# A fused AdaLN block on eight cores: the order of the start-up and of the first three tiles

## The chip, the cores and the metric

The kernel runs on the 8 cores of one Trainium2 chip, each core on its own two of the 16 sequences, with no traffic between cores. A core has five engines with a queue of instructions each: TensorE (PE, matmuls into PSUM), VectorE (DVE), ScalarE (ACT), GpSimd (POOL) and SyncE (SP). SP, ACT and POOL also start DMAs; 16 DMA engines of the core carry them all. Each engine runs its own queue strictly in order and waits on semaphores for the others. The metric is the device time in microseconds (us) of the slowest core.

## The reference, cut to what matters

```python
mod = (silu(c) @ wmod).reshape(16, 6, 1, -1)        # sa, ca, ga, sb, cb, gb; ga, gb kept at least 0.25 from 0
h = layernorm(x) * (1 + ca) + sa
x = x + ga * attn(h)
h = layernorm(x) * (1 + cb) + sb
x = x + gb * ffn(h)

def attn(h):
    x1 = ifft(fft(h) * filt(D)).real                # D: one number, from token 0 of sequence 0
    bits = (x1 @ W_el + b_el > 0);  corrected = golay_correct(bits)
    return x1 + corrected @ W_le + b_le

def ffn(h):
    r = clip(layernorm(h) @ RW.T + rb, -10, 10);  phi, idx = top_k(softplus(r), 8)
    S = phi.sum();  Z = phi / (S + 1e-6) * tanh(S)
    dyn = ((h @ unit_rows(U).T) * Z) @ unit_rows(V) * gamma      # over the chosen 8
    return gelu(h @ W1.T) @ W2.T + dyn
```

## The kernel before

**Tiles.** A core's 4096 tokens are 16 tiles of 256 tokens (two halves g of 128). Each engine's program is written out by hand as a Python function (`tensor_program`, `vector_program`, `scalar_program`, `gpsimd_program`, `sync_program`); the order of its lines is the order on the engine. Tiles 2 to 15 run through one loop, in which the FFN of tile t is interleaved with the filter of tile t+1 and the norm of tile t+2. Before it stand `pe_setup`, `v_setup`, `a_setup` (the modulation, the filter's tables, tile 0's filter) and `pe_pair`, `v_pair`, `a_pair` (the FFN of tiles 0 and 1 together and tile 2's filter). `pe_third` is the loop's pass for t = 2.

**The modulation** `wmod` (24 MB) is streamed as 24 units of 1 MB (`wmod_load` on SP, `pe_unit` on PE), four units a row of modulation. Units go through six buffers that lie in the memory of the W1 weights (`wm_st` in `w1t`), so load i waits until unit i-6 is used, and a W1 load waits for the units whose buffer it takes (`w1_load(q)`, q of 2 and more). `a_row` takes a finished row out of PSUM, `pe_bcast` and `a_bcast` spread it over 128 partitions. Rows 3 and 4 (units 12 to 19) are needed for tile 0's second norm; units 20 to 23 give the last row, the gate gb.

**The filter.** The FFT filter is applied as matmuls with Hankel matrices. Their 6 KB of generating data are written to DRAM (`ext_scr`) and read back by two DMAs on ACT's queue with overlapping rows (`cabst`, `nnst`: the Hankel copies); `pe_tables` turns them into the tables. For tile n, `v_uv` modulates the transposed norm (`h1t`, with the columns `sacol`) and forms sums and differences `uv`; `pe_lat`, `v_bits`, `pe_syn`, `v_syn`, `pe_ws`, `v_corr` form and correct the 24 bits; `pe_conv(n, g)` convolves half g; `a_qcopy` and `v_x2` add the result to x. `v_h2apply`/`v_h2half` make the second norm, which reaches `h2t` by a PE transpose (tiles 0 and 1) or over DRAM.

**The FFN.** `pe_pw1`/`a_pgelu` (tiles 0, 1) and `pe_w1`/`a_gelu` are the first product and its gelu, in 16 groups a tile through two PSUM banks; `pe_sub`, `pe_sub3`, `v_sub` the second product of tiles 0 and 1 in four rounds j over W2 slots that POOL loads (`w2_cast_load`) and SP stores as bf16 for later (`w2_store`); `pe_w2` that of the others. `pe_route` gives router logits and h·U, `v_clip`, `a_route`, `v_top`, `v_z` the chosen 8 and their factors; ACT's gelus stand behind the tanh of `a_route` on its queue.

**Router, U and V once.** The router weights (`wgc`) are scaled on ACT (`a_prep_wg`), their column means taken off (`pe_prep_mean`, `v_prep_mean`), a constant row formed (`pe_prep_router`). The norms of U's columns: ACT squares eight blocks (`a_prep_usq`), PE sums them with eight float32 matmuls (`pe_prep_usq`), then `v_prep_unorm`, `a_prep_unorm`, `v_prep_scale`. V's norms are squares on ACT with a sum (`a_vsq`), then `v_prep_vscale`.

The functions that the change touches, with the line numbers of the profile:

## Time and profile before

| | |
|---|---|
| three runs | 1497.52, 1478.12, 1313.08 us (median 1478.12) |
| profiled execution | 1314.06 us |
| its slowest core | 1313.0 us span (cores 1303.0 to 1313.0) |
| granted TensorE clock, mean of that core | 0.970 |
| PE busy | 1219.5 us, 93% |
| DVE / ACT busy | 919.9 us / 360.6 us |
| DMA of that core | 244.11 MB, mean 186 GB/s |

The rows further down are from the profiled execution, which stands beside the fastest of the three runs. All times in them are microseconds from the start of the span. The share of busy time is a mean over stages: the first 400 us (start-up and tiles 0 to 2) hold most of PE's idle time. In a row of a timeline the bracket at the end is the idle time of the engine just before, and what ended it.

### The profile page before, as it was taken

To read this page: it belongs to the slowest core of one execution; us is meant where nothing else is said; L and a number is where in the kernel's file an instruction comes from. 1 tells how busy PE (TensorE), PEld (TensorE's weight loads), DVE (VectorE), ACT (ScalarE), POOL (GpSimd) and SP (SyncE) were. 2 spreads that over 40 slices of the span, in tenths; PEclk is the share of its full clock that TensorE was granted. 3 is DMA by queue.
4 is the path that set the end of the run, shared out by engine and by line. 5 is a ranking of instruction groups with operands and counts; after the bars stand their busy time and mean duration, and the time that the engine had idled before them with its cause. 6 is when DMAs were issued, how large, how long until landed. Compare 5 with 4: busy or idle time off the path is not lost.

```text
span 1313.0 us, 23366 instructions; the slowest of 8 cores (1303.0 to 1313.0 us)
## 1 busy us (share of the span) xinstructions
PE 1219.5 (93%) x8005; PEld 755.1 (58%) x8005; DVE 919.9 (70%) x2048; ACT 360.6 (27%) x551; POOL 50.6 (4%) x98
## 2 busy tenths in 40 slices
...
GB/s 278 330 186 188 230 123 215 113 145 200 145 141 184 185 171 187 194 178 199 185 208 201 210 155 247 161 186 169 186 191 180 200 184 185 177 209 131 201 123 158
DMA packets 114439, 244.11 MB, mean 186 GB/s; under 512 B 27555, under 2 KB 58167, under 8 KB 112914
## 3 DMA queue, kind: packets, MB, share of 16 engines
...
q14 instruction: 51, 0.42, 0.1%
HBM read 219.94 MB, written 42.54 MB: 200 GB/s over the span
## 4 chain that ended last, share of the span: by engine, by line
PE 70%; DVE 13%; DMA 6%; DVEq 5%; issue 3%; ACT 1%; SPq 1%; ACTq 0%
PE ps L878 25%; PE ps L891 21%; PE ps L606 4%; PE ps L636 3%; PE ps L864 3%; PE ps L861 3%; DMA w1t<-wmod 3%; PE ps L915 2%; PE ps L839 2%; DMA h1t<-xt_scr 1%; PE ps L811 1%; DMA h2k<-ext_scr 1%; PE ps L835 1%; DVE h1t L1133 1%; DVE tmp L1175 1%
## 5 line engine op out<-in xcount | busy, mean ns | idle before, releaser
L878 PE MATMUL ps<-h2t,w1t 128*128 128x256 bf16 x3584 | 402.4, 273 | 1.3 <-ACT hid L1733 1.3
L891 PE MATMUL ps<-w2r,hid 128*128 128x512 bf16 x1760 | 391.0, 379 | 0.0
L878 PEld LDWEIGHTS ps<-h2t,w1t 128*128 128x128 bf16 x3584 | 351.1, 98 | 49.1 <-issue 1.5
L891 PEld LDWEIGHTS ps<-w2r,hid 128*128 128x128 bf16 x1760 | 172.2, 98 | 201.4
L1733 ACT ACTIVATE hid<-ps 128x512 bf16<-128x512 f32 x224 | 133.7, 597 | 371.2 <-PE ps L878 371.2
L861 PE MATMUL ps<-wgc,h2t 128*128 128x512 bf16 x256 | 62.1, 387 | 5.1 <-ACT h2t L1611 5.1
L774 PE MATMUL ps<-w1t,sil 128*4 128x256 f32 x384 | 38.2, 548 | 27.6 <-DMA w1t<-wmod 27.6
L864 PE MATMUL ps<-ut,h2t 128*128 128x512 bf16 x256 | 60.6, 379 | 0.0
L606 PE MATMUL ps<-h2t,w1t 128*128 128x256 bf16 x512 | 57.7, 273 | 3.0 <-ACT h2t L1602 3.0
L1716 ACT ACTIVATE hls<-ps 128x512 f32<-128x512 f32 x32 | 19.1, 597 | 145.6 <-PE ps L864 142.1
L1611 ACT ACTIVATE h2t<-h2k 128x1024 bf16<-128x1024 bf16 x28 | 29.5, 1052 | 101.7 <-DMA h2k<-ht_scr 101.7
L606 PEld LDWEIGHTS ps<-h2t,w1t 128*128 128x128 bf16 x512 | 49.7, 98 | 10.4 <-issue 3.7
L1164 DVE TENSOR_TENSOR tmp<-ps,bsb 128x256 f32<-128x256 f32 x32 | 13.6, 425 | 59.0 <-ACT bsb L1708 56.1
L1133 DVE TENSOR_SCALAR h1t<-h1t,sacol 128x256 bf16<-128x256 bf16 x128 | 34.2, 342 | 25.0 <-DMA h1t<-xt_scr 24.1
L1476 ACT ACT_TABLE_LOAD x38 | 48.8, 1283 | 10.1 <-issue 5.9
...
L1079 DVE BATCH_NORM_STATS2 st<-xs 128x6 f32<-128x512 f32 x64 | 39.6, 680 | 16.3 <-DMA xs<-x 13.5
L1708 ACT ACTIVATE bsb<-ps 128x256 f32<-128x256 f32 x32 | 12.3, 384 | 137.9 <-PE ps L840 137.9
L1221 DVE SCALAR_TENSOR_TENSOR rsb<-ps,rst,cnrb 128x512 f32<-128x512 f32 x32 | 24.0, 750 | 36.4 <-PE ps L861 34.4
L915 PE MATMUL ps<-vg,zt 128*128 128x512 bf16 x208 | 47.0, 379 | 0.0
L861 PEld LDWEIGHTS ps<-wgc,h2t 128*128 128x128 bf16 x256 | 25.2, 99 | 36.6 <-issue 7.6
L864 PEld LDWEIGHTS ps<-ut,h2t 128*128 128x128 bf16 x256 | 25.2, 98 | 30.6 <-issue 0.7
...
## 6 DMA issues: line engine op xcount, KB each, us to landing
w2r<-w2bf_scr SPq DMA_DIRECT2D x224, 512.0 KB, 4.9
...
xs<-x POOLq DMA_DIRECT2D x32, 512.0 KB, 4.9
out<-xs POOLq DMA_DIRECT2D x30, 512.0 KB, 3.1
...
w2r<-W2T POOLq DMA_DIRECT2D x16, 512.0 KB, 11.1
w2bf_scr<-w2r SPq DMA_DIRECT2D x16, 512.0 KB, 10.0
...
```

What stands on the lines that cost most here:

```text
L606: mm = pe.matmul(psap[:, 2 + m % 2, T * j:T * (j + 1)], w1t[:, grp, c, o:o + 128], h2t[:, tile, c, :], start=(c == 0), stop=(c == 7))
L636: mm = pe.matmul(bS[tile][g], hid_of[tile][w][:, 4 * (i % 2) + c, 128 * g:128 * (g + 1)], w2v[:, k % 4, c, :], start=(i == 0 and c == 0), ...
L774: mm = pe.matmul(psap[32 * q:32 * q + 4, 4 + 2 * (piece % 2), 0:256], sil[:, 2 * u + j, :], wm_st[i % 6][:, E * j + 256 * q:E * j + 256 * ...
L861: mm = pe.matmul(b0, h2t[:, n % 2, c, tg], wgc[:, c, :], start=(c == 0), stop=(c == 7))
L864: mm = pe.matmul(b1, h2t[:, n % 2, c, tg], ut[:, c, :], start=(c == 0), stop=(c == 7))
L878: mm = pe.matmul(psap[:, 2 + p % 2, T * j:T * (j + 1)], w1t[:, grp, c, o:o + 128], h2t[:, t % 2, c, :], start=(c == 0), stop=(c == 7))
L891: mm = pe.matmul(bout[g][i % 2], hid[:, w % 2, 4 * (i // 2) + c, 128 * g:128 * (g + 1)], w2v[:, k % 4, c, :], start=(w == 0 and i < 2 and ...
L915: mm = pe.matmul(bout[g][h], zt[:, k, 128 * g:128 * (g + 1)], vg[:, k, 512 * h:512 * (h + 1)], start=False, stop=(k == 3))
L1079: v.bn_stats(st6[:, g, h, :], src(g)[:, 512 * h:512 * (h + 1)])
L1133: v.tensor_scalar(h1t[:, :, c, :], h1t[:, :, c, :], sacol[:, 8 + c, b:b + 1], sacol[:, c, b:b + 1], ALU.mult, ALU.add)
L1476: act.add_instruction(mybir.InstLoadActFuncSet(name=nc.get_next_instruction_name(), act_func_set_id=set_id, ins=[], outs=[]))
L1733: act.activation(hid[:, (p // 4) % 2, 2 * (p % 4):2 * (p % 4) + 2, :].rearrange("p a b -> p (a b)"), psap[:, 2 + p % 2, :], AF.Gelu).then_ ...
```

## The change

Only the order and the means of the first 400 us or so change; the loop from t = 3 on is the same. Part by part:

- **SP** waits for both Hankel copies before it issues the loads of units 15 to 19. It also waits for the last W2 load into buffer 3 before the stores of slots 12 to 15.
- **POOL** issues W1's first load and then the router weights, and W1's loads 1 to 3 behind them (before: four W1 loads, then the router weights). The load of W2 slot 10 comes behind that of V.
- **PE in `pe_setup`**: unit 15 goes behind the tables and the syndrome matmul, unit 16 behind `pe_ws(0)`, and `pe_conv(0, 1)` ahead of units 18 and 19.
- **ACT modulates tile 1's transposed norm** as it takes it out of PSUM (`a_h1mod`, 16 activations), and `v_uv(1)` leaves its eight DVE instructions out.
- **`pe_pair`**: the router's constant row goes between `pe_syn(1)` and `pe_ws(1)`; the mean between groups 6 and 7 of tile 0. Tile 1's second norm is kept in `xnb` (before `h2k`), and DVE takes the statistics of both second norms behind it.
- **Norms of U**: 32 bf16 matmuls of 128 columns give the diagonal blocks of U's Gram matrix (`pe_prep_gram`), DVE keeps the diagonals (`v_prep_diag`), one float32 matmul sums them (`pe_prep_usq`). ACT's eight squares are gone.
- **V's squares on ACT** are packed two by two between fewer gelus; ACT waits for V two groups later.
- **t = 2**: `v_norm1(3)` goes ahead of the last `v_sub`, `v_uv(3)` ahead of `v_z(2)`, PE's transposes of tile 3 one group earlier, the syndrome steps between halves of `pe_w2(2, 0)`, and both convolutions ahead of `pe_w2(2, 1)`.

```diff
@@ sync_program
-        for i in range(15, 17):
-            wmod_load(sp, i)
-        for i in range(17, 20):
+        sp.wait_ge(S["cabst_d"], 16)
+        sp.wait_ge(S["nnst_d"], 16)
+        for i in range(15, 20):
             wmod_load(sp, i)
...
+        sp.wait_ge(S["w2c3"], 64)
         for s in range(12, 16):
             w2_store(sp, s)
@@ gpsimd_program
-        for q in range(4):
-            w1_load(pool, q)
+        w1_load(pool, 0)
         pool.wait_ge(S["sacol_mm"], 1)
         pool.wait_ge(S["dvec_c"], 1)
         pool.dma_start(out=wgc.ap().rearrange("p c j -> p (c j)"), in_=rwh[:]).then_inc(S["rw_d"], 16)
+        for q in range(1, 4):
+            w1_load(pool, q)
@@ pe_pair
         pe_lat(pe, 1)
         pe_syn(pe, 1)
+        pe_prep_router(pe)
         pe_ws(pe, 1)
...
-        for p in range(1, 8):
+        for p in range(1, 7):
             pe_pw1(pe, 0, p)
-        pe_prep_router(pe)
-        pe_prep_usq(pe)
+        pe_prep_mean(pe)
+        pe_pw1(pe, 0, 7)
         pe_h2(pe, 1, 0, 0)
         pe_h2(pe, 1, 0, 1)
-        for p in range(5):
+        pe_pw1(pe, 1, 0)
+        pe_pw1(pe, 1, 1)
+        pe_prep_gram(pe)
+        for p in range(2, 6):
             pe_pw1(pe, 1, p)
-        pe_prep_mean(pe)
-        pe_pw1(pe, 1, 5)
+        pe_prep_usq(pe)
         pe_h1(pe, 2, 0)
@@ pe_setup
-        pe_unit(pe, 15)
         pe.wait_ge(S["sacol_c"], 1)
         pe_tables(pe)
         pe_lat(pe, 0)
+        pe_syn(pe, 0)
+        pe_unit(pe, 15)
+        pe_ws(pe, 0)
         pe_unit(pe, 16)
-        pe_syn(pe, 0)
-        pe_ws(pe, 0)
-        pe_unit(pe, 17)
         pe_conv(pe, 0, 0)
         pe_h1(pe, 1, (5, 7))
+        pe_unit(pe, 17)
+        pe_conv(pe, 0, 1)
         pe_unit(pe, 18)
...
         pe_unit(pe, 19)
-        pe_conv(pe, 0, 1)
@@
+    def pe_prep_gram(pe):
+        pe.wait_ge(S["ut_d"], 16)
+        for j in range(4):
+            cols = slice(128 * j, 128 * (j + 1))
+            for c in range(8):
+                mm = pe.matmul(bS[0][1][:, cols], ut[:, c, cols], ut[:, c, cols], start=(c == 0), stop=(c == 7))
+        mm.then_inc(S["gram_mm"], 1)
+
     def pe_prep_usq(pe):
-        for c in range(8):
-            pe.wait_ge(S["usq"], c + 1)
-            pe.matmul(bS[0][1], onef[:], rsb[:, c % 2, :], start=(c == 0), stop=(c == 7)).then_inc(S["usq_mm"], 1)
+        pe.wait_ge(S["diag_c"], 1)
+        pe.matmul(bS[0][1], onef[:], rsb[:, 0, :], start=True, stop=True).then_inc(S["usq_mm"], 1)
@@ v_pair
         v_x2(v, 1, 0)
-        v_h2stats(v, 0)
         v_x2(v, 1, 1)
...
         v_h2apply(v, 1, 1)
+        v_h2stats(v, 0)
         v_h2stats(v, 1)
+        v_prep_diag(v)
+        v_prep_mean(v)
         v_prep_unorm(v)
         v_norm1(v, 2)
-        v_prep_mean(v)
         v_gate(v, 5, "gate_gb")
...
         v_clip(v, 2, 1)
+        v_norm1(v, 3)
         v_sub(v, 3, (0,))
         v_top(v, 2)
-        v_norm1(v, 3)
@@ a_pair
+        act.wait_ge(S["sub_c"], 8)
+        a_pgelu(act, 0, 12)
+        a_pgelu(act, 1, 12)
         act.wait_ge(S["v_d"], 16)
-        act.wait_ge(S["sub_c"], 8)
-        for p in range(12, 16):
-            a_pgelu(act, 0, p)
-            a_vsq(act, p - 12, 0)
-            a_pgelu(act, 1, p)
-            a_vsq(act, p - 12, 1)
+        for k in range(2):
+            a_vsq(act, k, 0)
+            a_vsq(act, k, 1)
+            a_pgelu(act, k, 13)
+        for k in range(2, 4):
+            a_vsq(act, k, 0)
+            a_vsq(act, k, 1)
+            a_pgelu(act, k - 2, 14)
+        a_pgelu(act, 0, 15)
+        a_pgelu(act, 1, 15)
```

Three places in the engines' queues. Line numbers behind the change are some lines higher. First PE between the tables and tile 0's convolutions; `ps<-w1t,sil` is one unit of the modulation, `ps<-uv,mwel` is `pe_lat`, `ps<-corr,ht_sb` `pe_syn`, `ps<-syn,ones` `pe_ws`, the four rows from `ps<-cab,uv` a `pe_conv`, and `ps<-ut,i` the first half of a broadcast. Before:

```order
L811 MATMUL ps<-uv,mwel 128x256 x8
L774 MATMUL ps<-w1t,sil 4x256 x8
L816 MATMUL ps<-corr,ht_sb 128x256
L820 MATMUL ps<-syn,ones 128x256
L774 MATMUL ps<-w1t,sil 4x256 x8
L835 MATMUL ps<-cab,uv 128x256 x4
...
L669 MATMUL ps<-idb,xnb 128x128 x16
L774 MATMUL ps<-w1t,sil 4x256 x8
L764 MATMUL ps<-ut,i 128x512
L765 MATMUL ps<-ut,i 128x512
L774 MATMUL ps<-w1t,sil 4x256 x8
L835 MATMUL ps<-cab,uv 128x256 x4
```

PE there with the change:

```order
L822 MATMUL ps<-uv,mwel 128x256 x8
L827 MATMUL ps<-corr,ht_sb 128x256
L778 MATMUL ps<-w1t,sil 4x256 x8
L831 MATMUL ps<-syn,ones 128x256
L778 MATMUL ps<-w1t,sil 4x256 x8
L846 MATMUL ps<-cab,uv 128x256 x4
...
L673 MATMUL ps<-idb,xnb 128x128 x16
L778 MATMUL ps<-w1t,sil 4x256 x8
L846 MATMUL ps<-cab,uv 128x256 x4
```

Unit 15 moved from ahead of the tables to behind `pe_syn(0)`, unit 16 ahead of the first convolution, unit 17 ahead of the second; units 18 and 19 follow.

Second, PE from tile 0's first product to the last units; `ps<-rsb,onef` is `pe_prep_usq`, `ps<-ut` the Gram blocks, `ps<-idb,xnb` under L669/L673 the transposes of tile 2 (`pe_h1(2)`). Before:

```order
L606 MATMUL ps<-h2t,w1t 128x256 x112
L786 MATMUL ps<-wgc,lnbc 128x512 x8
L787 MATMUL ps<-hls,onef 128x512
L799 MATMUL ps<-rsb,onef 128x512 x8
L678 MATMUL ps<-idb,h2k 128x128 x16
L606 MATMUL ps<-h2t,w1t 128x256 x80
L793 MATMUL ps<-wgc,oneb 128x512 x8
L606 MATMUL ps<-h2t,w1t 128x256 x16
L669 MATMUL ps<-idb,xnb 128x128 x16
L774 MATMUL ps<-w1t,sil 4x256 x32
```

PE there with the change:

```order
L610 MATMUL ps<-h2t,w1t 128x256 x96
L797 MATMUL ps<-wgc,oneb 128x512 x8
L610 MATMUL ps<-h2t,w1t 128x256 x16
L682 MATMUL ps<-idb,xnb 128x128 x16
L610 MATMUL ps<-h2t,w1t 128x256 x32
L805 MATMUL ps<-ut 128x128 x32
L610 MATMUL ps<-h2t,w1t 128x256 x64
L810 MATMUL ps<-rsb,onef 128x512
L673 MATMUL ps<-idb,xnb 128x128 x16
L778 MATMUL ps<-w1t,sil 4x256 x32
```

The sum of the squares now stands right ahead of tile 2's transposes; before, 112 matmuls and more stood between them.

Third, DVE at the same place; `rsb<-ps` is `v_prep_unorm`, which waits for that sum, and `st<-xs` the first instruction of `v_norm1(2)`, which makes the `xnb` that tile 2's transposes read. Before:

```order
L1183 BN_STATS st<-h2k 128x6 x4
L1089 BN_AGGR mv<-st 128x2 x2
L1455 TENSOR_SCALAR rsb<-ps 128x512
L1079 BN_STATS st<-xs 128x6 x4
L1089 BN_AGGR mv<-st 128x2 x2
```

DVE there with the change:

```order
L1198 BN_STATS st<-h2k 128x6 x4
L1101 BN_AGGR mv<-st 128x2 x2
L1198 BN_STATS st<-xnb 128x6 x4
L1101 BN_AGGR mv<-st 128x2 x2
L1472 TENSOR_TENSOR rsb<-ps,idb 128x128 x4
L1465 TENSOR_TENSOR wgc<-wgc,hls 128x512 x8
L1477 TENSOR_SCALAR rsb<-ps 128x512
L1091 BN_STATS st<-xs 128x6 x4
```

`v_norm1(2)` still stands behind `v_prep_unorm`, with the diagonals and the mean now ahead of both.

## Rows read from the trace of the kernel before

**Rows 1.** The chain in order of time: start us, us, what.

```profile
64.94 14.59 DMA h2k<-ext_scr
```

**Rows 2.** Timeline of PE, 79 to 112 us: start us, us, instruction, idle before.

```profile
79.66 0.36 PE L743 MATMUL ps<-zk,h2k 128*128 128x24 bf16 x8 [9.10 <-DMA h2k<-ext_scr]
...
98.73 0.61 PE L835 MATMUL ps<-cab,uv 128*128 128x256 bf16 x4
...
111.11 1.87 PE L811 MATMUL ps<-uv,mwel 128*128 128x256 bf16 x8 [5.39 <-DVE uv L1143]
```

**Rows 3.** DMA queues (packets, MB, share): 46:66, 68:80, 82:96, then 116:128 twice.

```profile
q1 hardware_dynamic: 1406, 5.42, 83.6%
...
q10 hardware_dynamic: 416, 0.43, 30.8%
...
q0 software_dynamic: 287, 2.10, 90.8%
...
q0 software_dynamic: 214, 1.50, 75.4%
q1 hardware_dynamic: 186, 0.76, 23.6%
```

**Rows 4.** DMA issues, KB each, median us to landing: whole span, then 100:135.

```profile
h2k<-ht_scr SPq DMA_DIRECT2D x112, 64.0 KB, 3.8
...
xs<-x POOLq DMA_DIRECT2D x2, 512.0 KB, 23.0
```

**Rows 5.** Timeline of DVE, 101 to 111 us.

```profile
101.33 0.42 DVE L1164 TENSOR_TENSOR tmp<-ps,bsb 128x256 f32<-128x256 f32 x1 [1.75 <-ACT bsb L1708]
...
106.14 2.14 DVE L1133 TENSOR_SCALAR h1t<-h1t,sacol 128x256 bf16<-128x256 bf16 x8
...
110.29 0.42 DVE L1143 TENSOR_TENSOR uv<-h1t 128x512 bf16<-128x512 bf16 x1
```

**Rows 6.** Timeline of PE, 117 to 177 us.

```profile
117.71 0.37 PE L820 MATMUL ps<-syn,ones 128*128 128x256 bf16 x1 [3.55 <-DVE syn L1152]
...
142.04 1.89 PE L786 MATMUL ps<-wgc,lnbc 128*128 128x512 bf16 x8
...
144.91 7.89 PE L799 MATMUL ps<-rsb,onef 128*128 128x512 f32 x16
...
155.42 8.89 PE L606 MATMUL ps<-h2t,w1t 128*128 128x256 bf16 x80 [1.73 <-ACT h2t L1602]
...
168.61 3.64 PE L774 MATMUL ps<-w1t,sil 128*4 128x256 f32 x64
...
176.17 0.59 PE L636 MATMUL ps<-w2r,hid 128*128 128x512 bf16 x2 [0.32 <-ACT bcg L1630]
```

**Rows 7.** Timeline of DVE, 148 to 161 us.

```profile
148.11 1.28 DVE L1045 SCALAR_TENSOR_TENSOR h2k<-tmp,rst,bcg 128x1024 bf16<-128x1024 f32 x1
...
152.91 0.69 DVE L1455 TENSOR_SCALAR rsb<-ps 128x512 f32<-128x512 f32 x1 [0.60 <-PE ps L799]
...
159.38 1.53 DVE L1109 TENSOR_SCALAR xnb<-xs,mv,rst 128x1024 bf16<-128x1024 f32 x2
```

**Rows 8.** Timeline of PE, 200 to 260 us.

```profile
200.88 0.59 PE L636 MATMUL ps<-w2r,hid 128*128 128x512 bf16 x2 [1.81 <-DVE tmp L1033]
...
259.80 0.59 PE L636 MATMUL ps<-w2r,hid 128*128 128x512 bf16 x2 [2.11 <-ACT ps L1589]
```

**Rows 9.** Windows: us, busy time and count by engine, PEclk, DMA share, GB/s.

```profile
262.00:264.00 2.00, 2.00 (x7) 0.62 (x5) 1.84 (x5) 0.00 (x0) 0.00 (x0) 0.50 0.33 127
```

**Rows 10.** Timeline of DVE, 276 to 314 us.

```profile
276.48 0.69 DVE L1033 TENSOR_TENSOR tmp<-ps,bcg 128x512 f32<-128x512 f32 x1 [1.74 <-PE ps L648]
...
313.13 2.47 DVE L1079 BATCH_NORM_STATS2 st<-xs 128x6 f32<-128x512 f32 x4
```

**Rows 11.** Timeline of POOL: the second load of tile 3's x.

```profile
300.38 0.53 POOL L432 DMA_DIRECT2D xs<-x  x1 [1.15 <-DMA out<-xs]
```

**Rows 12.** Its DMA, in the view of the tile xs.

```profile
DMA to landing us min/median/max: 5.0/5.0/5.0
```

More of the change, by code:

```diff
@@ L411, in gpsimd_program @@
         pool.dma_start(out=gambc, in_=AP(gamh, 0, [[0, 128], [1, E]])).then_inc(S["gam_d"], 16)
-        w2_cast_load(pool, 10)
         pool.wait_ge(S["w2_free"], 8)
         pool.dma_start(out=vg.ap().rearrange("p k d -> p (k d)"), in_=vh[:]).then_inc(S["v_d"], 16)
-        for s in range(11, 16):
+        for s in range(10, 16):
             w2_cast_load(pool, s)
@@ L499, in pe_third @@
         pe_w1(pe, 2, 2)
-        pe_w1(pe, 2, 3)
         pe_h1(pe, 3, 0)
-        for p in range(4, 8):
+        for p in range(3, 8):
             pe_w1(pe, 2, p)
-        pe_w2(pe, 2, 0)
         pe_lat(pe, 3)
+        pe_w2(pe, 2, 0, (0, 2))
+        pe_syn(pe, 3)
+        pe_w2(pe, 2, 0, (2, 4))
+        pe_ws(pe, 3)
         pe_w1(pe, 2, 8)
-        pe_syn(pe, 3)
         pe_w1(pe, 2, 9)
-        pe_ws(pe, 3)
+        pe_conv(pe, 3, 0)
         pe_w1(pe, 2, 10)
         pe_w1(pe, 2, 11)
-        pe_conv(pe, 3, 0)
+        pe_conv(pe, 3, 1)
         pe_w2(pe, 2, 1)
-        pe_conv(pe, 3, 1)
     def pe_pair(pe):
@@ L882, in pe_w2 @@
     def pe_w2(pe, t, w, part=(0, 4)):
-        if w == 0:
+        if w == 0 and part[0] == 0:
             pe.wait_ge(S["x3m_c"], 2 * t)
@@ L925, in vector_program @@
                 v.drain()
+                v_uv(v, n)
                 v_z(v, t)
-                v_uv(v, n)
                 v_bits(v, n)
@@ L1040, in v_h2apply @@
         if n:
[L1041 removed]
+            v.wait_ge(S["h1_mm"], 4)
         v.drain()
@@ L1131, in v_uv @@
                 v.wait_ge(S[f"h1t{g}"], 64 * (t - 3))
-        for c in range(8):
-            v.tensor_scalar(h1t[:, :, c, :], h1t[:, :, c, :], sacol[:, 8 + c, b:b + 1], sacol[:, c, b:b + 1],
-                            ALU.mult, ALU.add)
-        v.drain()
+        if t != 1:
+            for c in range(8):
+                v.tensor_scalar(h1t[:, :, c, :], h1t[:, :, c, :], sacol[:, 8 + c, b:b + 1], sacol[:, c, b:b + 1],
+                                ALU.mult, ALU.add)
+            v.drain()
         if t:
@@ L1451, in v_prep_mean, with v_prep_diag @@
         op.then_inc(S["wgc_c"], 1)
+    def v_prep_diag(v):
+        v.wait_ge(S["gram_mm"], 1)
+        for j in range(4):
+            cols = slice(128 * j, 128 * (j + 1))
+            op = v.tensor_tensor(rsb[:, 0, cols], bS[0][1][:, cols], idb[:], ALU.mult)
+        op.then_inc(S["diag_c"], 1)
     def v_prep_unorm(v):
-        v.wait_ge(S["usq_mm"], 8)
+        v.wait_ge(S["usq_mm"], 1)
         v.tensor_scalar(rsb[:, 0, :], bS[0][1], 1e-12, None, ALU.max).then_inc(S["un_v"], 1)
@@ L1485, in scalar_program @@
                 a_gelu(act, t, p)
-                if t == 2 and p == 3:
+                if t == 2 and p == 2:
                     a_h1(act, 3, 0)
@@ L1492, in scalar_program @@
                 a_gelu(act, t, p)
+                if t == 2 and p == 9:
+                    a_qcopy(act, n, 0)
+            if t == 2:
+                a_qcopy(act, n, 1)
             a_zt(act, t)
-            if t == 2:
-                a_qcopy(act, n, 0)
-                a_qcopy(act, n, 1)
             for p in range(12, 16):
@@ L1598, in a_h1, with a_h1mod @@
                            tpb[bank[g] if t == 1 else bank + g].rearrange("p c (a j) -> p a c j", a=4), AF.Copy).then_inc(S["h1_c"], 1)
+    def a_h1mod(act, t, bank):
+        b = 1 + t // TPB
+        for g in range(2):
+            act.wait_ge(S["h1_mm"], 2 * t + g + 1)
+            act.wait_ge(S["uv_c"], t)
+            for c in range(8):
+                op = act.activation(h1t[:, 4 * g:4 * (g + 1), c, :],
+                                    tpb[bank[g]][:, c, :].rearrange("p (a j) -> p a j", a=4), AF.Identity,
+                                    bias=sacol[:, c, b:b + 1], scale=sacol[:, 8 + c, b:b + 1])
+            op.then_inc(S["h1_c"], 1)
     def a_h2(act, t, bank, g):
```

45 lines of the change are left out of this document (18 added, 27 removed).

## The prediction, made before the changed kernel ran

> **What bounds the kernel now.** PE is busy 93% of the span, and the loop from t = 3 on isn't touched, so only the first 400 us can move, where PE waits. I read the chain in order of time first, then PE's timeline for its idle brackets, then the DMA queues there. The chain hangs from 64.94 on one transfer, a Hankel copy of 14.59 us [rows 1]; PE stands 9.10 us for it and starts the tables at 79.66 [rows 2]. The next long stand is 5.39 us ahead of `pe_lat(1)` at 111.11, which waits for DVE [rows 2]. I call that start L1 and the start of the first W2 round, 176.17 [rows 6], S; S - L1 is 65.1 us. From L1 to S PE is nearly full. The sum is made in three stretches: to L1, from L1 to S, and behind S. The DMA engines are what the first stretch is short of: from 68 to 80 the copies had 30.8% of them, 82 to 96 W1's casting loads 90.8% [rows 3].
>
> **To L1: the copies gain, the held units lose.** The copies alone: 416 packets took 30.8% of 12 us on 16 engines, 3.7 us [rows 3]. Issued at 64.94 with the units' queue run dry, and with 1.4 us to the first packet (an estimate: the 3.8 us of a 64 KB reload [rows 4] less its transfer and landing), they land at about 70.0, 9.7 us earlier than 79.66. Bounds: 68.7 (3.8 us, the nearest short reload [rows 4]) and 79.5 (nothing gained, a rival below). The Trainium skill (DMA: Bandwidth & Descriptors, Anatomy of one DMA) gives 2.0 us plus bytes over 436 GB/s, by which 0.43 MB would land 3.0 us after the issue, at 67.9 as an estimate. By that figure the sum below would be 2.1 us lower, 1315.2. I stay with the engines' time in the row: no run here shows these overlapping rows that fast.
>
> At 70.0 five unit loads on SP start at once, and on POOL, which waits for the same two semaphores, W1's load 0, the router weights and W1's load 1. From 46 to 66 the units' queue moved 5.42 MB in 83.6% of 20 us: 3.08 us a unit, 15.4 us for five [rows 3]. Two W1 loads were 287 packets in 90.8% of 14 us, 0.71 us a packet on one engine [rows 3]; at 152 packets a load (the 2.10 MB of that row stand for two loads of 1 MB with a few packets outside it) three take 20.2 us. Side by side the queues take turns by packet: in 116:128 POOL's sent 214 and the units' 186, with 75.4% and 23.6% of the time [rows 3], since a cast packet is the longer. A unit packet is then 0.24 us where it was 0.19 alone, 1.5 us more over 456 turns. From first packets at 71.5 all is through at 71.5 + 15.4 + 20.2 + 1.5 = 108.6. The order inside is bounded by who starts first: units 15 and 16 land at 76 to 83 and 91 to 98, but units 17, 18 and 19 are last either way, near 102.4, 105.5 and 108.6.
>
> Behind unit 17 stand on PE its own matmuls (0.91 us each at full clock from 3.64 / 4 [rows 6], twice that after an idle spell; taken 1.9), then `pe_conv(0, 1)`. From that convolution's start to `v_x2` it is 2.6 us (98.73 to 101.33 [rows 2, 5]), `v_x2` 4.8 (101.33 to 106.14 [rows 5]), `v_uv(1)` 4.6 to 110.71, of which the 2.14 of modulation [rows 5] now lies on ACT beside `v_x2`; then 0.4 to L1. 102.4 + 1.9 + 2.6 + 0.5 (half cold) + 4.8 + 2.4 + 0.4 = 115.0. The other branch, unit 19 at 108.6, two broadcasts and a row of ACT, ends earlier. So L1 is **3.9 us later**, not 10 earlier: the engines idle while the loads are held, and three casting loads that used to come behind the units now share with them. The chip's DMA work is not shortened. Range -1 to +6.
>
> **From L1 to S: the squares leave, a stall comes.** Out go the eight float32 matmuls, 7.9 us [rows 6]. The router's row (142.04 to 144.91, 2.9 us [rows 6]) goes under the 3.55 us in which PE waits for `v_syn(1)` at 117.71 [rows 6]; if that wait were gone it would cost its 2.9 again, 5 cold. In come the Gram blocks: 8 matmuls of 512 columns take 1.89 us [rows 6], so 32 of 128 take 1.9, and one float32 sum, 7.89 / 8 = 1.0. DVE's four diagonals and the mean lie beside PE's groups 2 to 5 of tile 1.
>
> Of these, PE reaches tile 1's transposes 10.8 us earlier with the mean's 1.9 still ahead, 8.9 net; but they wait for tile 1's norm, ready at 149.4 [rows 7], L1 + 38.3. Its chain sheds the first statistics (2.5 us by the same four instructions [rows 10]) and about 1 us of a cold convolution: L1 + 35. With the 2.6 us from 152.8 to 155.42 [rows 6] shortened by the half already done, tile 1's groups start at L1 + 36.9, against 44.3. Six groups (1.75 each), Gram and sum end at L1 + 50.3.
>
> Now PE stands before `pe_h1(2)`, and this is the change's trap: those transposes read what `v_norm1(2)` makes, and DVE has `v_norm1(2)` behind `v_prep_unorm`, which waits for the sum that PE has only just finished. Before, the sum ended at 152.8, the norm at 160.9, and PE had 14 us of groups in between. From the start of `v_prep_unorm` (152.91) to the first half of `xnb` (159.38 + 0.77) it is 7.2 us [rows 7]. Nothing on PE covers it: 7.3 us idle, queued behind it the units 20 to 23, the last two groups of tile 1 and S, and on ACT the table loads for U and the row of the gate. An idle spell of 2.11 us [rows 8] already left the granted clock at 0.50, the 1.2 GHz level, in 262:264 [rows 9], so the units start cold: up to 3.6 us more, I take 2. So S = L1 + 50.3 + 7.3 + 1.3 (transposes) + 5.6 (units) + 3.6 (two groups) = L1 + 68.1, **3.0 us later** relative to L1. Bounds +1 (warm units) and +4.7.
>
> **Behind S.** (a) S is late for PE alone, since the row of the gate is out about 1.7 us sooner before S than it was (0.32 us then [rows 6]). So DVE's chain through gate, `v_uv(2)` and U's scaling runs ahead, and the 1.81 us that PE waited at 200.88 [rows 8] mostly go: **-1.6**. What is late next there is PE itself. (b) V's squares: PE waited 2.11 us for the last one at 259.80 [rows 8] and ran cold behind it. Packed two by two they end two gelus earlier. PE's gain is capped by DVE, which comes to the next step at 276.48 with only 1.74 us of idle [rows 10]: **-1.5**, range -0.5 to -1.7. (c) t = 2: tile 3's x lands at 300.38 + 5.0 = 305.4 [rows 11, 12], so `v_norm1(3)` (7.3 us [rows 7]) ends at 312.7, the two halves of `v_sub` (3.1) and `v_top` (1.5) at 317.2, against 313.13 before [rows 10]. ACT's gelus stand behind that tanh, so PE's third group starts some 4 us later. Against this, the transposes no longer wait, and the convolution comes ahead of four matmul groups' worth of `pe_w2` (3.4 us): **-0.2**, range -2 to +2. (d) SP's new wait ahead of the stores of slots 12 to 15, slot 10 behind V, tile 1's norm in `xnb`: nothing; their readers come tens of us later.
>
> **Sum.** +3.9 + 3.0 - 1.6 - 1.5 - 0.2 = +3.6 on the profiled 1314.06: **1317.7 us**, +0.3%. That execution stands beside the fastest of the three runs (1313.08); the median, 1478.12, is of runs 12% longer, whose clock the rows don't show, so the forecast is for executions like the profiled one.
>
> **Rivals.**
> 1. *The units get through first.* If the DMA engines served SP's five loads ahead of POOL's, unit 17 would land at 81 and the whole chain to L1 keep the 9.7 us: L1 near 101, total 1317.7 - 14 = 1304. For it: SP's hardware queue starts sooner than POOL's. Against: the equal packet counts [rows 3].
> 2. *The change doesn't do what it says: the copies land no sooner.* If 14.59 us were their own latency and not the company, everything from 70.0 on moves 9.5 us: 1327. For it: small packets. Against: they had under a third of the engines [rows 3].
> 3. *Slower, by the x of tile 3.* `v_sub`, `v_top`, the tanh and all gelus of tile 2 now stand behind that load. Every us that it lands later than 5 is a us for PE. Should it meet traffic as tile 2's x did, 23.0 us [rows 4], PE loses 18: 1336, slower; past 27 us it is over 2%. Against: 5.0 us there [rows 12], with POOL's queue empty.
>
> **How the numbers follow.** Forecast 0.70, rival 1 0.17, rival 2 0.08, rival 3 0.03, others 0.02. The forecast's own terms span about 1311 to 1325. Eight in ten reach to rival 1 and toward rival 2: 1302 to 1326. A difference under 2%, 26 us, is about what a measurement of this kernel can tell from none; a gain of 26 would need the 9.7 us in full, no stall before `pe_h1(2)` and every small term at its best: 0.03. A loss of 26 needs rivals 2 and 3 together: 0.03. Same 0.94.
>
> **What would show it.** The copies land near 70, and the tables start there. Unit 17's matmuls run after 100, with PE idle ahead of units 15, 16 and 17, and `pe_lat(1)` near 115. PE idles 7 us, waiting for DVE's `xnb`, right behind the float32 sum of U; the clock is at its lower level there. No stand at the second W2 round, none ahead of round 2; a stand of 5 us ahead of tile 2's third group. I am wrong if unit 17 lands before 90, if PE doesn't stand at `pe_h1(2)`, or if tile 3's x is late.

## The result and the profile after

The changed kernel took 1321.23 us (median of 11 runs; the kernel before 1313.56, median of 11). Executions in which one half of the cores ran at a lower granted clock are left out of every comparison, and four of the runs further down, which had only such executions, are compared by cores 0 to 3 alone, in executions in which these four kept the higher clock, with the same cores of the kernel before. The ratio is 1.0057, 95% interval 1.0044 to 1.0071: slower by 0.6%, some 7.5 us. A steadier measure than the slowest core is the mean span of all eight. It was 1308.1 us before (14 executions) and 1313.6 changed (9), 5.5 more. These 14 are not the executions behind the ratio; against them the slowest core is 6.6 us later (1313.8 and 1320.4), and two later sets of the kernel before have means of 1309.0 and 1308.6. So the loss is 4.6 to 5.5 us on the mean and 6.6 to 7.5 on the slowest core. The forecast was 3.6, or 1317.7 us. That the profiled execution took 1317.37 is luck: it is the shortest of the nine (1317.37 to 1324.27).

The stretches of the forecast, as means of the eight cores of the two profiled executions, each time read from that core's PE timeline (the sum runs to the fourth latent product, behind which the two programs are the same):

| start of | before | changed | stretch alone | forecast |
|---|---|---|---|---|
| the tables | 79.0 | 68.1 | -10.9 | -9.7 |
| `pe_lat(1)` (L1) | 109.3 | 114.1 | +4.8 from the start | +3.9 |
| first W2 round (S) | 174.6 | 184.5 | +5.1 | +3.0 |
| `pe_lat(2)` | 220.4 | 229.0 | -1.3 | -1.6 |
| `pe_sub3(1)` | 280.1 | 287.6 | -1.1 | -1.5 |
| `pe_lat(4)` | 394.1 | 399.3 | -2.3 | -0.2 |
| sum | | | +5.2 | +3.6 |

The chain of the changed kernel in order of time, which answers to [rows 1]:

```profile
63.61 3.75 DMA h2k<-ext_scr
...
68.45 32.06 DMA w1t<-wmod
100.65 1.89 PE ps L778 x16
```

The copy takes 3.75 us instead of 14.59. In its place the chain has a unit of the modulation that is 32.06 us under way. PE's timeline there answers to [rows 2]:

```profile
68.61 0.39 PE L747 MATMUL ps<-zk,h2k 128*128 128x24 bf16 x8
...
77.70 1.89 PE L778 MATMUL ps<-w1t,sil 128*4 128x256 f32 x16
...
90.05 1.89 PE L778 MATMUL ps<-w1t,sil 128*4 128x256 f32 x16 [10.14 <-DMA w1t<-wmod]
...
100.65 1.89 PE L778 MATMUL ps<-w1t,sil 128*4 128x256 f32 x16 [4.45 <-DMA w1t<-wmod]
102.47 1.03 PE L846 MATMUL ps<-cab,uv 128*128 128x256 bf16 x4
...
111.51 1.49 PE L768 MATMUL ps<-vg,i 4*128 4x512 f32 x2 [1.92 <-ACT vg L1664]
...
114.64 0.61 PE L822 MATMUL ps<-uv,mwel 128*128 128x256 bf16 x2
```

The 9.10 us in which PE waited for the copies are now 10.14 for unit 16 and 4.45 for unit 17 (L778; 16 matmuls), and the convolution of half 1 starts behind unit 17. For unit 15, at 77.70, PE did not wait. The last row is L1 (the view ends at 115 and shows its first 2 matmuls only). It has no bracket: PE comes to it without a pause from the broadcast behind unit 19, for which it had waited 1.92 us for ACT's row of the modulation. DVE had made the input of L1, the last of `uv`, about 1 us before:

```profile
113.10 0.42 DVE L1158 TENSOR_TENSOR uv<-h1t 128x512 bf16<-128x512 bf16 x1
```

The DMA queues from 80 to 96 show why (packets, MB, share; q0 carries POOL's casting loads, q1 SP's units), beside [rows 3]:

```profile
q0 software_dynamic: 297, 2.17, 78.5%
q1 hardware_dynamic: 298, 1.16, 23.2%
```

The two queues sent nearly the same number of packets, and a packet of POOL's, with about twice the bytes (7.3 against 3.9 KB), takes more than three times as long (78.5% against 23.2% of the time). The stretch from L1 to S on PE, which answers to [rows 6]:

```profile
118.33 3.19 PE L790 MATMUL ps<-wgc,lnbc 128*128 128x512 bf16 x7 [0.70 <-issue]
...
151.13 0.68 PE L682 MATMUL ps<-idb,xnb 128*128 128x128 bf16 x8 [0.73 <-DVE xnb L1057]
153.07 5.29 PE L610 MATMUL ps<-h2t,w1t 128*128 128x256 bf16 x32 [1.26 <-ACT h2t L1636]
158.20 1.95 PE L805 MATMUL ps<-ut 128*128 128x128 bf16 x32
159.99 7.15 PE L610 MATMUL ps<-h2t,w1t 128*128 128x256 bf16 x64
166.97 1.02 PE L810 MATMUL ps<-rsb,onef 128*128 128x512 f32 x2
175.65 1.86 PE L673 MATMUL ps<-idb,xnb 128*128 128x128 bf16 x16 [7.65 <-DVE xnb L1123]
177.44 5.04 PE L778 MATMUL ps<-w1t,sil 128*4 128x256 f32 x64
182.42 3.67 PE L610 MATMUL ps<-h2t,w1t 128*128 128x256 bf16 x32
186.14 0.38 PE L640 MATMUL ps<-w2r,hid 128*128 128x512 bf16 x1
```

Right behind the sum of U's squares (L810) PE stands 7.65 us for DVE's `xnb`, and the units behind it take 5.04 us, not 3.64. There is a second cold piece (one at a lower granted clock) that was not forecast: the first 32 matmuls of tile 1 (L610 at 153.07) take 5.29 us, where 32 take 3.67 at 182.42. The windows of these two pieces (us, busy time and count of PE, PEld, DVE, ACT and POOL, granted clock, DMA share, GB/s) show the clock:

```profile
153.00:158.00 5.00, 4.92 (x31) 3.73 (x32) 3.58 (x9) 0.60 (x1) 0.00 (x0) 0.66 1.03 347
176.00:182.00 6.00, 6.00 (x75) 3.04 (x76) 0.00 (x0) 5.07 (x6) 1.06 (x2) 0.64 0.01 3
```

Just ahead of the first piece PE had waited 0.73 us for DVE and 1.26 for ACT. That these waits cost the clock is not shown, since core 1 of the same execution has the longer waits there and runs on at full clock:

```profile
150.95 0.61 PE L682 MATMUL ps<-idb,xnb 128*128 128x128 bf16 x8 [1.50 <-DVE xnb L1057]
152.82 3.65 PE L610 MATMUL ps<-h2t,w1t 128*128 128x256 bf16 x32 [1.27 <-ACT h2t L1636]
```

The clock was also below full ahead of these waits, at 0.81, with PE busy throughout, for some microseconds from about 140 on, on all eight cores. Core 7:

```profile
142.00:152.00 10.00, 10.00 (x73) 7.35 (x70) 8.63 (x22) 4.46 (x8) 0.00 (x0) 0.81 0.99 216
```

Behind S the rows of PE that answer to [rows 8] and to the second row of [rows 10], and the one that shows tile 2's third group:

```profile
209.57 0.38 PE L640 MATMUL ps<-w2r,hid 128*128 128x512 bf16 x1 [0.75 <-DVE tmp L1045]
...
266.86 0.38 PE L640 MATMUL ps<-w2r,hid 128*128 128x512 bf16 x1
...
289.11 5.30 PE L640 MATMUL ps<-w2r,rsb 128*128 128x512 bf16 x16 [4.56 <-DVE tmp L1045]
...
324.38 3.23 PE L889 MATMUL ps<-h2t,w1t 128*128 128x256 bf16 x16 [5.76 <-ACT hid L1763]
```

The wait at the second W2 round fell from 1.81 to 0.75, and the one for V's squares is gone (no bracket at 266.86). The wait for DVE at 289.11 is longer, 4.56 against 3.16 us at 282.08 before: part of what V's packing gives is taken back there, as the cap of the forecast had it. The 16 matmuls behind that wait take 5.30 us on all eight cores; before they took 6.1 on the mean.

### The profile page after: what moved, and what is told of

Read it like the earlier page. It is cut to its first block, busy times and chain, and to the rows that moved or that the text cites. A ratio compares the mean times of both kernels' runs of the same rounds, so it can differ in the third digit from the quotient of the medians.

```text
span 1316.3 us, 23310 instructions; the slowest of 8 cores (1309.9 to 1316.3 us)
## 1 busy us (share of the span) xinstructions
PE 1216.1 (92%) x7937; PEld 758.1 (58%) x8023; DVE 918.6 (70%) x2044; ACT 359.5 (27%) x557; POOL 50.8 (4%) x98
## 4 chain that ended last, share of the span: by engine, by line
PE 65%; DVE 14%; DMA 9%; DVEq 5%; issue 3%; ACT 1%; SPq 1%; ACTq 0%; POOLq 0%
PE ps L889 25%; PE ps L902 21%; DMA w1t<-wmod 6%; PE ps L875 3%; PE ps L872 3%; PE ps L610 2%; PE ps L926 2%; PE ps L850 2%; DMA h1t<-xt_scr 1%; PE ps L640 1%; PE ps L822 1%; DVE tmp L1218 1%; PE ps L846 1%; DVE h2k L1137 1%; DVE xs L1192 1%
## 5 line engine op out<-in xcount | busy, mean ns | idle before, releaser
L889 PE MATMUL ps<-h2t,w1t 128*128 128x256 bf16 x3584 | 404.1, 274 | 5.8 <-ACT hid L1763 5.8
L902 PE MATMUL ps<-w2r,hid 128*128 128x512 bf16 x1717 | 384.1, 379 | 2.3
L778 PE MATMUL ps<-w1t,sil 128*4 128x256 f32 x384 | 39.1, 559 | 43.0 <-DMA w1t<-wmod 43.0
L610 PE MATMUL ps<-h2t,w1t 128*128 128x256 bf16 x512 | 61.2, 281 | 2.8 <-ACT h2t L1636 2.5
L610 PEld LDWEIGHTS ps<-h2t,w1t 128*128 128x128 bf16 x512 | 50.9, 100 | 12.4 <-issue 4.5
L778 PEld LDWEIGHTS ps<-w1t,sil 128*4 128x4 f32 x384 | 10.4, 104 | 67.3 <-issue 65.5
```

The source lines that it names most:

```text
L610: mm = pe.matmul(psap[:, 2 + m % 2, T * j:T * (j + 1)], w1t[:, grp, c, o:o + 128], h2t[:, tile, c, :], start=(c == 0), stop=(c == 7))
L778: mm = pe.matmul(psap[32 * q:32 * q + 4, 4 + 2 * (piece % 2), 0:256], sil[:, 2 * u + j, :], wm_st[i % 6][:, E * j + 256 * q:E * j + 256 * ...
L889: mm = pe.matmul(psap[:, 2 + p % 2, T * j:T * (j + 1)], w1t[:, grp, c, o:o + 128], h2t[:, t % 2, c, :], start=(c == 0), stop=(c == 7))
L902: mm = pe.matmul(bout[g][i % 2], hid[:, w % 2, 4 * (i // 2) + c, 128 * g:128 * (g + 1)], w2v[:, k % 4, c, :], start=(w == 0 and i < 2 and ...
```

## Experiments

Each is the changed kernel with the edit shown. L1 and S are as in the forecast; "mean" is that of the eight cores.

**Norm first.** In `v_pair`:

```diff
+        v_norm1(v, 2)
         v_prep_diag(v)
         v_prep_mean(v)
         v_prep_unorm(v)
-        v_norm1(v, 2)
```

> The changed kernel with one edit: VectorE makes tile 2's norm ahead of the Gram diagonals instead of behind the clamp of U's sums. Theory (the order of VectorE's queue makes PE stand at tile 2's transposes): the 7.65 us of idle there go, and the four units behind it run at full clock (3.6 us, not 5.0), so the first W2 round starts about 9 us sooner, at 62 us behind the second latent product instead of 71.5; some of it is given back, total 1321.2 - 8 = 1313, ratio to the kernel before 0.998 to 1.001. Rival (the transposes wait for something else, or the chain on VectorE and ScalarE behind the clamp sets the end): PE then stands as long at the first W2 round or at tile 2's latent product and the total stays within 2 us of 1321.

Measured: 1311.80 us, ratio to the kernel before 0.9982 (0.9971 to 0.9993), mean 1305.4: 8.2 us below the changed kernel and 2.7 below the one before. From L1 to S it takes 61.3 us, not 70.4. PE of its slowest core:

```profile
166.73 1.02 PE L810 MATMUL ps<-rsb,onef 128*128 128x512 f32 x2
167.59 1.06 PE L673 MATMUL ps<-idb,xnb 128*128 128x128 bf16 x16
168.58 3.64 PE L778 MATMUL ps<-w1t,sil 128*4 128x256 f32 x64
```

No bracket, and the units are back at full clock. The stand was DVE's order; one line moved in a queue turns the change from slower to slightly faster.

**Gram blocks early.** In `pe_pair`:

```diff
         pe_h2(pe, 1, 0, 1)
-        pe_pw1(pe, 1, 0)
-        pe_pw1(pe, 1, 1)
         pe_prep_gram(pe)
-        for p in range(2, 6):
+        for p in range(6):
             pe_pw1(pe, 1, p)
```

> The changed kernel with one edit: the 32 Gram matmuls stand right behind tile 1's second-norm transposes, in PE's wait for ScalarE's copies, not two groups later. It is on the part of the sum from the second latent product to the first W2 round, which took 70.4 us (mean of the cores) where 68.1 was forecast, 2.1 of it ahead of the end of U's sum. Theory (those 2.1 are a half-idle PE at the transposes and a granted clock of 0.77 to 0.83 behind it): the Gram blocks fill the wait of 1.3 us and PE goes on nearly warm, so U's sum ends at 49.5 to 51 us behind the latent product instead of 52.4, the 7.6 us stand stays, and the total falls by 1.5 to 3 to 1318 to 1320. Rival (the clock stays low for as long whatever stands there): only the 1.3 us of the filled wait or less come back, U's sum at 51.2 to 52.4, total within 1.3 us of 1321.

Measured on cores 0 to 3: 1311.8 us, 2.9 above the kernel before there (1308.9), where the changed kernel was 4.8 above (1313.1 against 1308.3). So the edit is worth 1.9 us, uncertain by 1.6. U's sum ends at L1 + 50.5 on the mean of these cores, not 52.3. PE of core 0, then its window:

```profile
149.59 0.61 PE L680 MATMUL ps<-idb,xnb 128*128 128x128 bf16 x8 [2.13 <-DVE xnb L1055]
150.04 1.95 PE L803 MATMUL ps<-ut 128*128 128x128 bf16 x32
151.82 10.64 PE L608 MATMUL ps<-h2t,w1t 128*128 128x256 bf16 x96
...
170.95 1.87 PE L671 MATMUL ps<-idb,xnb 128*128 128x128 bf16 x16 [7.62 <-DVE xnb L1121]
```

```profile
153.00:162.00 9.00, 9.00 (x85) 8.06 (x84) 8.03 (x18) 2.98 (x5) 0.00 (x0) 1.00 0.73 292
```

Six groups take 10.64 us at a granted clock of 1.00. Cores 0 and 3 end U's sum at L1 + 49.8 and 50.1. On cores 1 and 2 the Gram blocks themselves run cold (2.89 us instead of 1.95), and the sum ends at 51.1. The filled wait and the clock behind it fit the theory; the run does not part the one from the other. The stand of 7.62 us is untouched.

**W1 late.** POOL:

```diff
+        pool.wait_ge(S["wm_d1"], 64)
         w1_load(pool, 0)
```

That count is reached when unit 19 has landed.

> The changed kernel with one edit: GpSimd holds W1's first load, the router weights and W1's second load until unit 19 has landed. Theory (the late units are due to three casting loads that share the DMA engines packet by packet): alone the five units need 3.1 us each from 68 on, unit 17 lands near 81 and unit 19 near 87, PE's second latent product starts at 101 instead of 114, total 1321.2 - 12 = 1309. Rival 1 (a unit is slow for its own reasons): the latent product moves by less than 4 us. Rival 2 (all DMA work up to W1's fourth load is one sum, so what the units gain the weights lose): the latent product is early, but PE then stands 8 us or more for the router weights or W1 and the total is within 3 us of 1321.

Measured: 1305.83 us, ratio 0.9939 (0.9923 to 0.9956), mean 1299.3. The expectation was 1309. With POOL's loads held, the units from 68 to 88 have the DMA engines to themselves, as the first row shows, and PE does not wait for unit 17 (85.15, no bracket; core 0):

```profile
q1 hardware_dynamic: 1376, 5.28, 82.0%
```

```profile
85.15 1.05 PE L779 MATMUL ps<-w1t,sil 128*4 128x256 f32 x16
87.38 0.60 PE L847 MATMUL ps<-cab,uv 128*128 128x256 bf16 x4 [1.19 <-DVE tmp L1185]
...
98.73 1.67 PE L823 MATMUL ps<-uv,mwel 128*128 128x256 bf16 x7
...
105.66 1.86 PE L791 MATMUL ps<-wgc,lnbc 128*128 128x512 bf16 x4 [3.94 <-DMA wgc<-RWT]
```

L1 is 96.9 on the mean of the cores, 17.2 us sooner. Rival 2 of that run is there in small: half of the cores then stand 3.9 to 5.7 us for the router weights, which come later, and L1 to S takes 73.2.

**No hold.** SP:

```diff
-        sp.wait_ge(S["cabst_d"], 16)
-        sp.wait_ge(S["nnst_d"], 16)
         for i in range(15, 20):
             wmod_load(sp, i)
```

> The changed kernel with one edit: SyncE issues units 15 to 19 without waiting for the Hankel copies, as before the change; PE's new order stays. Theory (holding the units leaves the DMA engines idle for some 8 us and pushes the units into W1's loads): the copies land late again, tables near 79.5, but every unit is there by 83, so the second latent product starts at 106 to 108 (before 109.3, changed 114.1, means of the cores) and the total is 1321.2 - 7 = 1314. Rival (the hold is worth its price, since the tables start 11 us sooner): the latent product starts at 114 or later and the total is 1321 or more.

Measured: 1324.21 to 1328.15 us (three executions), ratio 1.010 (1.0078 to 1.0121), mean 1314.7. L1 came at 108.3, as the theory had it, and S at 179.8, 4.7 sooner than changed. The total went the other way, for a reason that neither theory had. Four of the eight cores (0, 1, 6, 7) have windows like the first of these (core 6) from 180 to 340 us, the others (granted clock 0.97 to 1.00) like the second (core 4):

```profile
210.00:220.00 10.00, 10.00 (x40) 4.16 (x39) 5.44 (x11) 4.26 (x5) 1.59 (x3) 0.81 1.02 199
```

```profile
210.00:220.00 10.00, 9.95 (x53) 4.79 (x53) 4.70 (x10) 4.21 (x5) 0.90 (x2) 1.00 1.00 200
```

PE is full in both, at a granted clock of 0.81 in the one: 40 matmuls instead of 53 in 10 us. The other four end at 1307.7 to 1312.2, mean 1309.8, the four at 0.81 at 1320.7 to 1327.1.

**No hold, norm first.** Both edits:

> The changed kernel without SyncE's hold of units 15 to 19, and with tile 2's norm ahead of the Gram diagonals. The run without the hold alone had half of its cores at a granted clock of 0.81 from 180 to 340 us, 10 us and more lost there, and 1328 in all; its other four cores reached the first W2 round 4.7 us sooner than the changed kernel. Theory (the low clock follows on PE's 7.6 us stand and the dense work behind it): with the stand gone no core shows 0.81, and the total is 1312 (the norm first, with the hold) less 3 to 5: 1307 to 1309. Rival (the low clock comes with the loads that are not held, whatever PE does): cores at 0.81 again and 1315 to 1320.

Measured on cores 0 to 3: 1302.1 us, 6.8 below the kernel before there; the norm first alone was 2.8 below on these cores (1305.5 against 1308.3). So without the hold it is 4.0 less, uncertain by 1.6, and no stretch of 6 us or more on these four cores shows 0.81. The hold by itself, with W1's loads where the change puts them, is a loss of about 4 us. That the low clock needs PE's stand fits these two runs, but not the others: the changed kernel has its 0.81 ahead of the stand (142:152 above), and the norm first with W1 held until unit 17, the last pair of runs below, has 0.81 on four cores without that stand and with the hold in place. What brings it stays open.

**The old order of tile 2's pass.** `pe_third`, the branch for t = 2 of `vector_program` and of ACT's loop, and the end of `v_pair` as before the change:

```diff
-        v_norm1(v, 3)
         v_sub(v, 3, (0,))
         v_top(v, 2)
+        v_norm1(v, 3)
```

> The changed kernel with the order of tile 2's pass as before the change (PE, VectorE and ScalarE: transposes of tile 3 behind four groups, the norm of tile 3 last, one W2 group as a whole, convolutions later). Theory from the two traces: from the W2 round behind V to the fourth latent product it took 114.0 us before and 111.7 changed (means of the cores), so the new order earns 2.3 us, not the 0.2 forecast: with the old order the fourth latent product comes 2 us later and the total is 1323 to 1324. Rival (the 2.3 us come from starting late into a stretch where VectorE had slack): same total as the changed kernel within 1 us.

Measured on cores 0 to 3: 1315.7 us (mean of six executions), 6.8 above the kernel before, where the changed one is 4.8 above: the new order earns 2.0, uncertain by about 2. That fits the theory and does not quite exclude the rival. PE of core 3, to hold against the 5.76 us at 324.38 above:

```profile
322.75 3.65 PE L889 MATMUL ps<-h2t,w1t 128*128 128x256 bf16 x32 [1.26 <-ACT hid L1762]
328.62 1.32 PE L673 MATMUL ps<-idb,xnb 128*128 128x128 bf16 x16 [2.22 <-DVE xnb L1123]
...
391.22 3.21 PE L872 MATMUL ps<-wgc,h2t 128*128 128x512 bf16 x8 [4.52 <-ACT h2t L1644]
```

The old order has the two short waits instead of one long one, and on this core pays at the second `pe_route` (4.52 against 1.94 us at 386.64 in the changed kernel), with its first matmuls cold: 3.21 us against 1.89. Core 1 pays at the first one instead.

**W1 late and norm first**, both edits:

> Both edits of the two runs named for the late W1 loads and for the norm first. If the two costs are separate and PE is the bound of both stretches, they add: 1321.2 - 12 - 8 = 1301, ratio to the kernel before 0.991. If the loads of W1, U and x behind them take up the gain (one sum of DMA work), it is near the better of the two alone, 1309.

Measured: 1299.16 us, ratio 0.9891 (0.9870 to 0.9911), mean 1292.6. The two gains nearly add: 14.3 and 8.2 us of the means alone, 21.0 together. What is left is the router weights on half of the cores (core 0):

```profile
107.57 1.86 PE L791 MATMUL ps<-wgc,lnbc 128*128 128x512 bf16 x4 [7.23 <-DMA wgc<-RWT]
```

**Tries at that rest.** All three have W1 late and the norm first, and with them the router weights as the first held load (POOL) and the Gram blocks early; the same with units 20 to 23 issued at W1's load 2, or 1, instead of 3 (SP, last two lines, 1 for 2 in the third):

```diff
-        w1_load(pool, 0)
         pool.wait_ge(S["sacol_mm"], 1)
         pool.wait_ge(S["dvec_c"], 1)
...
-        for q in range(1, 4):
+        for q in range(4):
             w1_load(pool, q)
...
-        sp.wait_ge(S["w1_d3"], 16)
+        sp.wait_ge(S["w1_d2"], 16)
```

> The changed kernel with four edits: the held W1 loads and the norm first (together 1299.2), the router weights as the first of the held loads, and the Gram blocks right behind tile 1's transposes. In the run with the first two, PE stood 1.5 to 7.2 us for the router weights, and on half of the cores the first W2 round came at 68 us behind the second latent product, on the others at 62. Theory (the router weights alone make that difference): all cores at 61 to 62, less 1.5 for the Gram blocks; total 1299 - 4 to 6 = 1293 to 1295, ratio to the kernel before 0.985. Rival (the loads are one sum, W1's first load is then the late one): PE stands as long at tile 0's first group and the total stays at 1297 to 1300.

> The kernel of the four edits with one more: SyncE issues units 20 to 23 when W1's load 2 has landed, not load 3. In the run with four edits PE no longer stood for the router weights, but half of the cores stood 11 to 13 us for these units, which were issued at 120 on the good cores and at 127 on the others. Theory (the units start too late behind a longer row of casting loads; one load earlier is some 7 us): the stand falls to 5 us or less on those cores, their first W2 round comes at 62 to 68 us behind the second latent product instead of 74, and the mean of the cores is 3 to 4 us below the 1295 of the run with four edits: about 1292, the slowest core at 1296. Rival (the sum of the loads decides: what the units gain, W1's load 3 and U lose): PE stands 4 us or more at tile 0's later groups or at the Gram blocks, mean of the cores 1294 to 1297.

> As the run with the wait for W1's load 2, but for load 1: units 20 to 23 start another 7 us sooner, beside W1's loads 2 and 3. Theory: no stand at these units on any core, but W1's load 3 shares its time with four unit loads; if it lands before 129 on the slow cores nothing is lost and the mean of the cores is 1290 to 1292. Rival (equal turns by packet delay load 3 by 5 us or more): PE stands at tile 0's seventh group and the total is at or above the run with load 2.

Measured: cores 0 to 3 of the first at 1296.0, 12.8 below the kernel before there (15.3 with two edits alone); the second a ratio of 0.9899 (0.9880 to 0.9918), mean 1293.3; the third 0.9901 (0.9877 to 0.9926), mean 1293.9. None is better: on the mean of the cores, each against the kernel before beside it, the two edits alone gain 15.5 us, the second try 15.7 and the third 15.1, all uncertain by about 1. The wait moves along the row of loads, to units 20 to 23 in the first (core 0) and to W1's load 3 in the third (core 5):

```profile
169.75 1.89 PE L776 MATMUL ps<-w1t,sil 128*4 128x256 f32 x16 [11.06 <-DMA w1t<-wmod]
```

```profile
129.51 3.57 PE L608 MATMUL ps<-h2t,w1t 128*128 128x256 bf16 x16 [3.90 <-DMA w1t<-W1T]
```

The theory of each fails; the rival, that the loads are one sum, fits. What is left to try is to start the sum sooner:

```diff
-        pool.wait_ge(S["wm_d1"], 64)
+        pool.wait_ge(S["wm_d5"], 48)
```

The new count is reached with unit 17. The first of the two runs has this, the norm first and the loads in the changed kernel's order; the Gram blocks stand where the changed kernel has them.

> The changed kernel with the norm first and W1's first load, the router weights and W1's second load held until unit 17 has landed, not unit 19. Held until unit 19 they were issued at 87 to 89, and half of the cores then stood 4 to 7 us for the router weights (total 1299.2, mean of the cores 1292.6). Theory (the second latent product hangs on unit 17 alone, and the casting loads are one long row that should start as early as that allows): loads issued at 81 to 82, the latent product still at 97 to 99, the stand for the router weights at most 2 us on any core, mean of the cores 1289 to 1291, slowest 1295 to 1297. Rival (units 18 and 19 then share by turns and the second norm's broadcast of tile 0 is late): the latent product at 100 or later, PE standing ahead of tile 0's norm transposes, total 1299 or more.

> As the run that holds the loads until unit 17, with the router weights as the first of them. Theory (with the row of loads some 6 us earlier, units 20 to 23 come in time even behind it): no stand for the router weights, at most 3 us at units 20 to 23, mean of the cores 1288 to 1291. Rival (the sum of the loads decides, as in the runs with the router weights first before): a stand of 8 us or more at units 20 to 23 on half of the cores, mean of the cores 1293 or more.

Measured: the first 1298.66 us, ratio 0.9876 (0.9860 to 0.9892), mean 1291.9; the second, with the router weights first, 1299.40, 0.9890 (0.9872 to 0.9908), mean 1292.6. The stand for the router weights on the first one's slowest core:

```profile
102.71 1.86 PE L791 MATMUL ps<-wgc,lnbc 128*128 128x512 bf16 x4 [0.98 <-DMA wgc<-RWT]
```

The mechanism came in the main: a stand of 1 us there, and L1 at 98.1 on the mean. The rival is there in part: cores 2 and 4 stand 4.5 and 2.7 us for unit 19, with L1 at 102.8 and 102.3. With the router weights first, six cores stand 0.7 to 5.0 us for unit 19, and L1 is 100.3 on the mean; no core stands for the router weights or for units 20 to 23, so neither the theory nor the rival of that run has its limit right. The gain of the first is under the expected one. Its cores 0 to 3 have 0.81 from 150 to 164 and from 186 to 200 us, without the stand at `pe_h1(2)` (core 1):

```profile
150.00:160.00 10.00, 10.00 (x111) 6.02 (x109) 5.59 (x10) 7.10 (x9) 1.06 (x2) 0.81 0.99 329
```

They end at 1294.2 on the mean, cores 4 to 7 at 1289.7 (1309.5 and 1308.0 in the kernel before beside it). That this is the missing part fits and is not shown. The version with the norm first and W1 held until unit 17 beats both kernels, by 1.2% the one before; against the one with unit 19 the difference is inside the interval.

## Why the prediction was right and wrong

The range held the time (1302 to 1326), and the sign and "within 2%" came true. The three mechanisms on which the sum rests are in the trace: held units that share with casting loads, the stand at `pe_h1(2)`, and V's squares. Two signs did not come: PE did not idle ahead of unit 15, and 0.75 us of stand are left at the second W2 round. The size was off: +3.6 forecast, +5.5 on the mean of the cores and about +7.5 on the slowest.

**To L1: 0.9 short, and partly by luck.** Unit 16 came at 90.05 (forecast 91 to 98), unit 17 at 100.65 (102.4), L1 at 114.64 on the profiled core (115.0), 114.1 on the mean. The price of sharing is confirmed by taking it away: L1 at 96.9. The branch that ends last was the wrong one. The forecast has L1 wait for `v_uv(1)` and says of unit 19, its two broadcasts and the row of ACT that they end earlier. On all eight cores it is the other way round: DVE is done 0.7 to 1.7 us before L1, and PE is still in the last broadcast, ahead of which it stood for ACT's row. Unit 17 came 1.75 us sooner than forecast and brought DVE's branch to an end at 113.5; that L1 is near 115.0 all the same is the doing of the branch that was set aside. The copies took 3.75 us where the forecast had 5.1 (64.94 to 70.0). The Trainium skill's figure (DMA: Bandwidth & Descriptors, Anatomy of one DMA), which is for DMAs that GpSimd starts while these were started by ACT, gave 3.0 as an estimate; the trace is 0.75 above it. The sum by that figure is 1317.7 - 2.1 = 1315.6, not the 1315.2 of the forecast. The faster copies did not make the sum lower, since the loads behind them, not the tables, end the stretch.

**From L1 to S: the step that failed, +5.1 for +3.0.** The trap was seen and its price was right: the stand 7.6 us on the mean of the cores (7.3 forecast), transposes and units behind it 6.8 (6.9). The term that was mis-sized stands ahead of it: "Six groups (1.75 each), Gram and sum end at L1 + 50.3". They ended at L1 + 52.4. Of the 2.1, 0.9 is a later start (L1 + 37.8 for 36.9), the other 1.2 the granted clock: on the profiled core 0.66 in 153:158, where the first 32 matmuls took 5.29 us. Before, the same place with 1.73 us of idle stayed at full clock (80 matmuls in 8.89 us [rows 6]), and the forecast carried that over, though it had priced a cold spell for the longer stand. What takes the clock down there stays open. It is not the short waits alone: core 1 has the same waits, runs its 32 matmuls in 3.65 us and ends U's sum at L1 + 50.5, as forecast; by core the sum ends at L1 + 50.5 to 53.4. The run with the Gram blocks early ends it 1.7 us sooner. The router's row cost nothing, as forecast: `pe_ws(1)` came 1.6 us later behind L1, tile 0's first group at L1 + 15.4 as before (15.5).

**Behind S: three signs right, the third size not.** (a) -1.3 for -1.6 and (b) -1.1 for -1.5, both with the wait that was named next. (c) -2.3 for -0.2. The third group stood 5.76 us where a stand of 5 was forecast. x of tile 3 landed 5.4 us behind its issue (5.0 forecast), and DVE stood for it:

```profile
311.62 2.47 DVE L1091 BATCH_NORM_STATS2 st<-xs 128x6 f32<-128x512 f32 x4 [5.41 <-DMA xs<-x]
```

What comes back is more than the 3.4 us counted: the waits at both `pe_route` fell from 6.0 to 3.0 us on the mean of the cores. About 0.8 us of the 2.3 lies ahead of tile 2's new order: the 16 matmuls at 289.11 took 5.3 us for 6.1. The old order costs 2.0, uncertain by about 2. This error went against the one before it; without it the total would have been further off.

**What stays open.** From 5.5 us on the mean to some 7.5 on the slowest core. About 0.9 of these 2 us is that the two figures rest on different executions of the kernel before. For the rest, the cores lie further apart at L1 in the changed kernel's profile (110.8 to 117.4) than before (106.9 to 111.1). Four cores of the nine executions end above 1320, at mean clocks of 0.955 to 0.966, but others at 0.955 to 0.960 end at 1311 to 1319, so the mean clock does not tell the late cores from the others.

**Rivals.** Units first (1304): excluded by the equal packets, and it is what W1 late makes true by hand: L1 at 96.9 where that rival had 101. Copies no sooner: excluded. x of tile 3: it was 0.4 us later than forecast, and PE's stand at the third group was 5.76 us, where that rival has 18 more than the forecast's 5. A run without the hold that also has W1 late was not made.
